# Six rows of a token summed by one strided reduction on VectorE, instead of by adds on two engines

## The diff under test

The two instructions for one batch on VectorE each sum the six rows of 128 tokens into a new tile, six, reading row by row of a channel with a stride of 256 floats. One add then brings ps_y in. GpSimd no longer adds anything of yk.

```diff
-            def add_pair(n):
-
-                pool.wait_ge(yk_loaded[n % 3], 48 * (n // 3 + 1))
-                ge(pool, s["t_comb"], n - 1)
-                g.tensor_tensor(pair[:, n % 2], yk[:, n % 3, :, 4 * D:5 * D], yk[:, n % 3, :, 5 * D:6 * D], ALU.add)\
-                    .then_inc(s["t_pair"], 1)
-
-            add_pair(0)
             for n in range(B):
-                if n + 1 < B:
-                    add_pair(n + 1)
                 pool.wait_ge(s["t_comb"], n + 1)
...
             def combine(n):
 
                 dve.wait_ge(yk_loaded[n % 3], 48 * (n // 3 + 1))
+                for i in range(TT):
+                    ins = v.tensor_reduce(six[:, n % 2, i], yk[:, n % 3, i].rearrange("p (k c) -> p c k", c=D),
+                                          axis=AX.X, op=ALU.add)
+                ins.then_inc(s["t_acc"], 1)
+                dve.wait_ge(s["t_acc"], n + 1)
                 dve.wait_ge(s["down_done"], N + n + 1)
                 ge(dve, s["t_gated"], n - 1)
-                total = acc[:, n % 2]
-                terms = [yk[:, n % 3, :, k * D:(k + 1) * D] for k in range(4)] + [pair[:, n % 2]]
-                for j, term in enumerate(terms):
-                    if j:
-                        dve.wait_ge(s["t_acc"], n * 4 + j)
-                    if j == 4:
-                        dve.wait_ge(s["t_pair"], n + 1)
-                    v.tensor_tensor(total, term, total if j else ps_y[n % 2][:], ALU.add)\
-                        .then_inc(s["t_acc"] if j < 4 else s["t_comb"], 1)
+                v.tensor_tensor(acc[:, n % 2], six[:, n % 2], ps_y[n % 2][:], ALU.add).then_inc(s["t_comb"], 1)
```

More of the change, by code:

```diff
@@ L1010, in ffn @@
         acc = carve([P, 2, TT, D])
-        pair = carve([P, 2, TT, D])
+        six = carve([P, 2, TT, D])
         gated = carve([P, 2, TT, D])
@@ L1022, in ffn @@
             gucp_done wdcp_done down_done y_done iw_done
-            ws_loaded t_pair t_acc t_comb t_gated out_ready""".split()
+            ws_loaded t_acc t_comb t_gated out_ready""".split()
         s = {n: sem(n) for n in names}
```

## The program it belongs to

```python
# routed: each token's six expert outputs, weighted, and summed
routed = jnp.einsum('tef,efd,te->td', act, wd, combine)
shared = silu(h @ sg) * (h @ su) @ sd
x = x + gb * (routed + shared)
```

## The kernel as it stood

| what | value |
|---|---|
| time, median of three runs | 1132.63 us |
| the profiled execution: its time | 1129.36 us |
| the profiled execution: its span | 1127.6 us |
| VectorE busy, share of the span | 854.7 us, 76% |
| GpSimd busy, share of the span | 666.6 us, 59% |
| the last stage, from 960 us on: VectorE's adds with ps_y (L1346) | 16 of 677 ns |
| VectorE's other adds (L1346) | 64 of 743 ns |
| GpSimd's add of the pair (L1129) | 16 of 1425 ns |
| GpSimd's gate (L1137) and residual (L1141) | 16 of 1276 ns, 16 of 1355 ns |
| 1031 to 1039 us: VectorE busy, GpSimd busy, DMA share | 6.96 us, 3.58 us, 0.88 |

### Profiler output for the unedited kernel

One profiled execution on the slowest core, in us unless ns is written; L12 is line 12 of the kernel. 1 busy time (PEld: TensorE's weight loads), 2 busy tenths in 40 slices (PEclk: granted clock), 3 DMA queues, 4 the chain that ended last, 5 costly groups with the idle time before them and its releaser, 6 DMA issues. The chain is left out here.

```text
span 1127.6 us, 24624 instructions
## 1 busy us (share of the span) xinstructions
PE 893.4 (79%) x7421; PEld 823.2 (73%) x7421; DVE 854.7 (76%) x2277; ACT 652.5 (58%) x1377; POOL 666.6 (59%) x874
## 2 busy tenths in 40 slices
PE   3377999999999999987204777999999999665662
PEld 3256888888888888876203667999999999665662
DVE  7254788888888888885304888999999988458887
ACT  1244677777777777655103666777788877422220
POOL 6321225666666666757740567777777777634544
PEclk9978999999999999998556999999999999888887
DMA  4297889989989999943229886666666664278984
GB/s 128 36 105 93 118 123 157 183 182 182 182 175 183 182 181 181 176 139 120 106 94 327 284 288 212 180 196 195 195 193 198 194 190 129 95 280 304 308 284 171
DMA packets 148739, 204.40 MB, mean 181 GB/s; under 512 B 19859, under 2 KB 125565, under 8 KB 148608
## 3 DMA queue, kind: packets, MB, share of 16 engines
q1 hardware_dynamic: 122848, 147.47, 55.3%
q0 software_dynamic: 21408, 51.18, 15.3%
q10 hardware_dynamic: 4352, 4.20, 1.1%
HBM read 96.52 MB, written 80.80 MB: 157 GB/s over the span
## 5 line engine op out<-in xcount | busy, mean ns | idle before, releaser
L1116 POOL DMA_INDIRECT yk_scratch<-y_sb,iw x254 | 265.2, 1044 | 126.6 <-ACT y_sb L1174 63.0
L1374 PE MATMUL ps_gu<-x_hi,gu_s 128*96 128x256 f32 x1272 | 274.9, 301 | 52.2 <-DVE act L1355 42.6
L1374 PEld LDWEIGHTS ps_gu<-x_hi,gu_s 128*96 128x96 f32 x1272 | 196.0, 172 | 54.9 <-issue 39.0
L305 POOL DMA_INDIRECT xs_scratch<-rows,slot_u x192 | 193.0, 1005 | 59.4 <-issue 54.6
L597 DVE TENSOR_REDUCE mx<-ps 128x2 f32<-128x512 f32 x256 | 174.9, 684 | 70.3 <-PE ps L826 67.7
L454 ACT ACTIVATE pt<-ps 128x512 f32<-128x512 f32 x256 | 153.1, 608 | 83.9 <-PE ps L840 78.6
L1374 PE MATMUL ps_gu<-x_lo,gu_s 128*96 128x256 f32 x636 | 185.8, 292 | 0.0
L838 PE MATMUL ps<-q_st,k_st 128*128 128x256 f32 x512 | 139.9, 296 | 8.4 <-ACT pt L454 7.7
L840 PE MATMUL ps<-nmx,sel 128*128 128x256 f32 x512 | 133.2, 282 | 0.0
L1374 PE MATMUL ps_y<-wd_s,a_hi 96*128 96x256 f32 x636 | 122.5, 286 | 6.2 <-DVE a_lo L1358 5.1
L826 PE MATMUL ps<-k_st,q_st 128*128 128x256 f32 x512 | 115.8, 308 | 7.0 <-DVE mx L597 4.6
(11 more groups left out here) (197 smaller groups left out, 2090.3 us busy)
## 6 DMA issues: line engine op xcount, KB each, us to landing
xin<-xs_scratch SPq DMA_DIRECT2D x127, 264.0 KB
wres<-yk_scratch SPq DMA_DIRECT2D x16, 1536.0 KB, 6.8
wres<-in_wall SPq DMA_DIRECT2D x7, 1280.0 KB, 7.1
xs_scratch<-padt SPq DMA_DIRECT2D x33, 264.0 KB, 4.1
q_st<-qk_hi SPq DMA_DIRECT2D x64, 128.0 KB
k_st<-qk_hi SPq DMA_DIRECT2D x64, 128.0 KB
q_st<-qk_lo SPq DMA_DIRECT2D x64, 128.0 KB
k_st<-qk_lo SPq DMA_DIRECT2D x64, 128.0 KB
```

What stands on the lines that cost most here:

```text
L305: g.indirect_dma_start(out=xs_dram, out_offset=bass.IndirectOffsetOnAxis(ap=slot_u[:, n.p, j, k:k + 1], axis=0), in_=rows[:, n.p, j, k], i ...
L1116: g.indirect_dma_start(out=yk_dram, out_offset=bass.IndirectOffsetOnAxis(ap=iw[:, c % IB, i, 0:1], axis=0), in_=y_sb[:, c % YB, i], in_off ...
L1374: ins = t.matmul(out, a, b, start=start and i == 0, stop=stop and i == len(terms) - 1)
```

## On the chip

The kernel now needs 2.3% more time.

The changed kernel took 1160.36 us, the median of four runs (1159.01 to 1161.11), against 1134.87 us of the kernel before, now the median of four as well (1131.4 to 1137.47). The ratio of the runs is put at 1.0233, with a 95% interval of 1.0209 to 1.0256 (the two medians alone divide to 1.0225): it is slower.

A forecast was written before the change was run, and what follows sets the result against it. VectorE was taken to bound the last stage: combining 2.7 us longer, less 1.1 us of slack, gives 1.6 us a batch over some 14 batches, 22 us, plus some 4 us at the end: 1158 us, range 1137 to 1176 us.

The forecast's parts named there:

- The price of a reduction: Each VectorE reduction in the last stage: 0.13 us fixed plus 1536 elements at the strided 1.72 ns, 2.77 us.
- VectorE as the bound: Last stage: VectorE works back to back except about 1.1 us a batch; of 2.7 us more combining, 1.6 us is paid.
- slack: VectorE's wait for ScalarE's x_hi in each last-stage batch, about 1.1 us, taken to absorb added work before any is paid.
- The count: Last stage: 1.6 us a batch over some 14 batches gives 22 us; the three last combines add some 4 us.
- What the freed GpSimd gives: Last stage: GpSimd losing its pair of rows gives nothing, as VectorE's adds ran without a gap at 0.72 us each.
- The way to no slowdown: Long stride costs nothing: reduction 1.8 us, 0.75 us more a batch mostly fits the slack, about 1136 us; within half a per cent 0.2.

## Afterwards

### Why the prediction was right, and where a step missed

The main cause of the slowdown is the stride at which VectorE's reduction reads. Each of the two reductions of a batch reads 1,536 floats that stand 1,024 bytes apart and takes 2798 ns. With the reads alone changed to neighbours, the same instruction takes 1742 ns, and the kernel takes 1135.77 us, which is 1.0015 times the time before (0.9992 to 1.0037), where the changed kernel is at 1.0233.

- **The price of a reduction.** It was put at 2.77 us, from two reductions of the kernel before: 553 ns for 384 neighbouring floats and 791 ns for 384 floats that stand 24 bytes apart. These differ in the number of their sums too, 64 and 12, which was put at nothing. It measured 2798 ns. That the stride makes this price is shown: at 4 and at 8 bytes it is 1742 ns, at 16 bytes 2900 ns. That a rate read at 24 bytes would hold at 1,024 was taken without a reason; the two prices at 16 and at 1,024 bytes bear it out.
- **VectorE as the bound.** The prediction said that VectorE had about 1.1 us of idle time in a batch, and that what goes beyond is paid, 1.6 us. Combining, the work from the first read of the six rows to their sum, takes 2.67 us more (6.17 for 3.50), and a batch takes 1.51 us more on the average of the first twelve; 1.16 us went into the idle time, which is gone from the trace. So this step holds for a large addition.
- **What "slack" meant.** For a small addition that step fails. The idle time, in which VectorE waits for x_hi (the input of a later batch as ScalarE rounds it), was treated as free until it is full. With six plain adds on VectorE, combining takes 0.73 us more than before, VectorE still waits for x_hi, and yet a batch takes 0.41 us more; with neighbours reduced, 0.21 of 0.54, and with reads 8 bytes apart 0.27 of 0.54. The trace of the kernel before bears a reason, though no run took the loop apart. The combining that begins at 1031.80 us is followed by GpSimd's gate and residual, to 1038.16 us. That result lets SyncE issue the next load of six rows, at 1038.19 us, and behind it the load of a later input, at 1039.62 us. ScalarE's x_hi waits for that input until 1047.10 us, VectorE's x_lo follows at 1047.76 us, and the combining behind it, two batches after the first, begins at 1048.47 us. What combining gains in length would be added to this loop, and as the loop spans two batches, half of it would come back in each. By the same reason 1.34 us of the 2.67 in the changed kernel would be paid through the loop alone (an estimate); VectorE's own work, at 1.51 us, is only a little above that.
- **The count.** 22 us over some 14 batches and 4 us at the end were forecast. It was 18.1 us over 12 batches, 2.7 us for the 13th, which no x_lo follows and which therefore has no idle time to fill, and 5.0 us for the last three: 25.8 us. That the sum came out is in part luck: sixteen batches with three at the end leave 13 and not 14, and this surplus made up for an end that was put too low.
- **What the freed GpSimd gives.** The prediction gave it no gain, as VectorE's adds ran without a gap. The stretch of the two a_lo, VectorE's subtractions beside GpSimd's gate and residual, stayed: 33.0 us in all before and after. A small gain was overlooked: in three batches of the kernel before, where GpSimd added its pair beside them, VectorE's four adds took 3.25, 3.26 and 3.83 us instead of 2.87, 1.7 us in all, and with the pair this is gone.
- **What the moved work costs.** With six plain adds on VectorE, and nothing of the sum on GpSimd, the kernel takes 1138.60 us, a ratio of 1.0052 (1.0033 to 1.0071), which is some 6 us. The kernel that reduces neighbours has moved the same work, and lost at most about 4 us. So the moved work is the smaller part of the 26 us, and how small depends on the instructions that do it.
- **The way to no slowdown.** It was put at 1136 us, if the long stride cost nothing. The kernel that reads neighbours took 1135.77 us. The number is right, but the idle time did not take up all of the addition: some 2.5 us were lost over twelve batches, and 1.2 us gained over the last three (15.2 us for 16.5).

### What to carry to other kernels

Before a sum over a few rows is turned into one reduction, look at how far apart the reads of its innermost axis are: here a reduction of floats at 8 bytes cost no more than at 4, and at 16 and at 1,024 bytes it cost 1.6 to 1.7 times as much, which made two reductions (5.5 us) dearer than five adds of whole rows (3.6 us). Another instruction in the same trace that read with a stride priced it well here, at a quarter of the size. Before idle time of an engine is counted as free, see whether it ends a loop that runs through that engine's own output: here 0.2 to 0.4 us of an addition of 0.5 to 0.7 us was paid although idle time was left.

### What the runs showed of the hardware that was not expected

- The price of a stride rises between 8 and 16 bytes and was no higher at 1,024: 1742, 1742, 2900 and 2798 ns at 4, 8, 16 and 1,024 bytes, for 1,536 floats in each partition. The shorter of the two dear strides is a little dearer than the longer.
- Reductions aren't held up by GpSimd where adds are. Beside the multiplication and the addition of GpSimd for the batch ahead, two reductions took 3.41 us, as always, while five adds with both operands in SBUF took 5.11 us instead of 3.60. The Trainium skill (SBUF — State Buffer, section Who interferes with whom) says that a VectorE instruction with two SBUF inputs contends with a GpSimd instruction that reads SBUF, and that a reduction never does on trn2; both rows agree. That gave the changed kernel a little back at the end: its last batch, where the adds had stood beside GpSimd's gate and residual, lost 1.05 us instead of 2.7 (5.10 us before, from 1116.75 to 1121.85; 6.15 after, from 1145.35 to 1151.50). The batch ahead of it lost 1.66 us, as its adds had stood beside GpSimd's add of the last pair, which is no longer made.
